# Loading x a second time for the residual sum, with other buffer counts and ranks

## The chip, the cores and the metric

The kernel runs on the 8 cores of one Trainium2 chip, each on two of the 16 sequences; the cores exchange nothing. The metric is the device time in microseconds of the slowest core: 896.63 us before, the median of three runs (893.82 to 898.43). The profile and its trace are of one execution on its slowest core, core 6.

## The reference, cut to what matters

Each core computes, for two sequences of 2048 rows of 1024 float32 values:

```
h   = layernorm(x)                       # over the 1024 values
q, k, v = h @ Wq, h @ Wk, h @ Wv         # 16 heads of 64; 4 key/value heads
q, k = rotary(q), rotary(k)
a   = softmax(causal(q k^T / 8)) v       # 4 query heads share a k/v head
x1  = x + layernorm(a @ Wo + bo)
y   = x1 + layernorm(layernorm(x1) @ Wffn + bffn)   # 1024 x 1024, built from two tensor-train cores
```

## The kernel before, in words

**Tiles and steps.** A tile g (0 to 31, 16 in each sequence) is 128 rows. Its steps, by the names in the plan: `load` (SyncE, x into `xf`), `st1`, `ag1`, `ep1` (VectorE, statistics of x), `r1`, `n1`, `xb` (GpSimd, the normalised bf16 tile), `xtd` (SyncE, a DMA transpose into `xt`), three halves of `qkv` on TensorE, `rot` (VectorE) and `rotp` (GpSimd) for the rotation, `ktd` and `qtd` (SyncE, transposes into the key store `kt` and `qt`), `sq` (ScalarE, squares, for a bound on the scores), `nt` (TensorE, turns the norms), `cb` (VectorE, that bound). Then the attention: for key block by key block a score product `s`, an exponential `exp` on ScalarE of 1024 columns for two groups of heads, and the value products `av`; tile i of a sequence has 2(i + 1) such units, 272 in a sequence. `rec` and `norm` (VectorE) make `ctxs`, `ctd` (SyncE) transposes it, two halves of `wo` follow on TensorE, then `we` (VectorE, into `x1f`), statistics, and `x1`: x1f = x1f * rstd + xf. `x1b` (GpSimd), `x1d` (SyncE) and two halves of `ffn` on TensorE follow, `fe`, statistics, `x2`, `y` (GpSimd, in place in `x1f`) and `yo` (SyncE, the store of y).

**Dense jobs.** A half of `qkv`, `wo` or `ffn` is eight weight steps, each a 64-row matmul on the array's lower rows and one on the upper rows, at the same time and often of two different jobs; some are done as one matmul of 128 rows. So a tile has 48 + 32 + 32 = 112 dense 64-row matmuls. All pass through one line (770).

**The order.** `plan()` steps through a model of the five engines and writes out the order in which each engine and SyncE's queue does its steps; the program follows this order whatever the real times are, each step waiting for its inputs by semaphores. On VectorE, GpSimd and SyncE the first ready step in the order of a rank is taken (SyncE: `ctd` and `x1d` 0; `ktd`, `qtd` and `xtd` 1; `yo` 2; `load` 3). TensorE does scores when a pair of PSUM banks is free, then value products, and dense jobs in what is left. Among the dense jobs that are ready `next_job` takes the one with the smallest g + offset, which is 0 for `qkv`, w for `wo` and f for `ffn`:

```
kn = dict(look=500, early=1, full=1, q=0.0, w=1.6, f=2.8)
...
prio = g + off + nb / n_half - (0.3 if nb else 0)
```

**What holds what.** `xf` has five buffers, and a tile of x stays in its buffer from `load` until the residual sum `x1` (line 1139) has read it; so the load of tile g waits for `x1` of tile g - 5 (line 1454). `qt` has three: `ktd` of tile g waits for the scores of tile g - 3. `x1f` has three: `we` of tile g waits for the store of tile g - 3. `xb`, `xt`, `rot`, `ctxs`, `ctxt`, `x1b` and `x1t` have two each: `norm` of tile g waits for `ctd` of tile g - 2, and that for `wo` of tile g - 4; `x1b` of tile g waits for `x1d` of g - 2, and that for `ffn` of g - 4.

Of the kernel before, what the change touches and what calls it, by code (L numbers as in the profile page):

```python
# [8 lines left out]
ALU = mybir.AluOpType  # L9
AX = mybir.AxisListType  # L10

D = 1024
# [7 lines left out]
KV_SLOTS = 20  # L20
EA_SLOTS = 8
EB_SLOTS = 24
X_BUFS = 5
QT_BUFS = 3
X1_BUFS = 3
DENSE_BANKS = 4
SINGLE_UNTIL = 5

# [57 lines left out]
def plan(knobs=None):  # L86


    kn = dict(look=500, early=1, full=1, q=0.0, w=1.6, f=2.8)
    kn.update(knobs or {})  # L90
    done = {}
    clock = {"PE": 0.0, "DVE": 0.0, "ACT": 0.0, "POOL": 0.0, "SP": 0.0}
# [18 lines left out]
    def first_of_phase(g, j):  # L111
# [25 lines left out]
        "ep3": ("DVE", 2, 110, 150, tiles, lambda g: (("ag3", g), old("r3", g - 1))),  # L137
        "ag4": ("DVE", 2, 130, 205, tiles, lambda g: (("st4", g, 1), old("m4", g - 2))),
        "ep4": ("DVE", 2, 110, 150, tiles, lambda g: (("ag4", g), old("r4", g - 1))),
        "x1": ("DVE", 3, 1200, 1340, tiles, lambda g: (("r2", g), ("we", g, 1), ("x", g))),  # L140
        "x2": ("DVE", 3, 1200, 1340, tiles, lambda g: (("r4", g), ("x1b", g))),
        "st2": ("DVE", 3, 610, 690, halves, lambda g, nb: (("we", g, nb), old("ag2", g - 1))),
        "st3": ("DVE", 3, 610, 690, halves, lambda g, nb: (("x1", g), old("ag3", g - 1))),
# [36 lines left out]
        "x1c": ("DVE", 0, 600, 690, tiles[LAST:], lambda g: (("x1p", g), ("ffn", g - 2, 1))),  # L180
        "yo": ("SP", 2, 420, 3500, most, lambda g: (("y", g),)),
        "load": ("SP", 3, 420, 4000, [(g,) for g in range(2, NTILES)],
                 lambda g: (("x1", g - X_BUFS) if g >= X_BUFS else ("wqd", g - 2),)),
    }

    nxt = {name: 0 for name in side}
# [355 lines left out]
def build_nc():  # L542
# [18 lines left out]
    with contextlib.ExitStack() as st:  # L561
        def sb(name, shape, dt):
            return st.enter_context(nc.sbuf_tensor(name, shape, dt))
# [12 lines left out]
        g1b = sb("g1b", [32, 256], BF16)  # L576
        dlt = sb("dlt", [32, 8], F32)
        xf = [sb(f"xf{k}", [128, D], F32) for k in range(X_BUFS)]
        xb = [sb(f"xb{k}", [128, D], BF16) for k in range(2)]
        xt = [sb(f"xt_s{k}", [128, D], BF16) for k in range(2)]  # L580
        pa = [sb(f"pa{k}", [128, 512], F32) for k in range(3)]
# [64 lines left out]
        s_wl, s_bo, s_bf = sem("wlast_in"), sem("bo_in"), sem("bffn_in")  # L646
        s_wq = [sem(f"wqkv_in{k}") for k in range(3)]
        s_xf = [sem(f"xf_in{k}") for k in range(X_BUFS)]
        s_xt = [sem(f"xt_in{k}") for k in range(2)]
        s_qt = [sem(f"qkt_in{k}") for k in range(QT_BUFS)]  # L650
        s_ct = [sem(f"ctxt_in{k}") for k in range(2)]
# [254 lines left out]
        def _(v):  # L906
# [41 lines left out]
            for ev in order["DVE"]:  # L948
# [155 lines left out]
                elif name == "we":  # L1104
                    nb = ev[2]
                    cs = slice(512 * nb, 512 * nb + 512)
                    if unmet(p_wo[nb], g + 1):
                        v.wait_ge(p_wo[nb], g + 1)
                    if unmet(s_bo, 16):
                        v.wait_ge(s_bo, 16)  # L1110
                    if unmet(s_y[g % X1_BUFS], 16 * (g // X1_BUFS)):
                        v.wait_ge(s_y[g % X1_BUFS], 16 * (g // X1_BUFS))
                    v.tensor_tensor(out=x1f[g % X1_BUFS][:, cs], in0=f32_of(("wo", g, nb)), in1=bob[:, cs],  # L1113
                                    op=ALU.add).then_inc(v_we, 1)
                elif name == "st2":
                    nb = ev[2]
                    if unmet(v_we, 2 * g + nb + 1):
                        v.wait_ge(v_we, 2 * g + nb + 1)
                    if unmet(v_mv2, g):
                        v.wait_ge(v_mv2, g)  # L1120
                    stats(st2, x1f[g % X1_BUFS], nb, v_st2)
                elif name == "ag2":
                    if unmet(v_st2, 2 * (g + 1)):
                        v.wait_ge(v_st2, 2 * (g + 1))
                    if unmet(g_n2, g - 1):
                        v.wait_ge(g_n2, g - 1)
                    v.bn_aggr(out=mv2[g % 2][:], in_=st2[:]).then_inc(v_mv2, 1)
                elif name == "ep2":
                    if unmet(v_mv2, g + 1):
                        v.wait_ge(v_mv2, g + 1)  # L1130
                    if unmet(g_r2, g):
                        v.wait_ge(g_r2, g)
                    add_eps(mv2[g % 2], 1, v_ep2)
                elif name == "x1":
                    if unmet(g_r2, g + 1):
                        v.wait_ge(g_r2, g + 1)
                    if unmet(v_we, 2 * (g + 1)):
                        v.wait_ge(v_we, 2 * (g + 1))
                    v.scalar_tensor_tensor(out=x1f[g % X1_BUFS][:], in0=x1f[g % X1_BUFS][:], scalar=rs2[g % 2][:, 0:1],  # L1139
                                           in1=xf[g % X_BUFS][:], op0=ALU.mult, op1=ALU.add).then_inc(v_x1, 1)  # L1140
                elif name == "st3":
                    nb = ev[2]
                    if unmet(v_x1, g + 1):
                        v.wait_ge(v_x1, g + 1)
                    if unmet(v_mv3, g):
                        v.wait_ge(v_mv3, g)
                    stats(st3, x1f[g % X1_BUFS], nb, v_st3)
                elif name == "ag3":
                    if unmet(v_st3, 2 * (g + 1)):
                        v.wait_ge(v_st3, 2 * (g + 1))  # L1150
                    if unmet(g_x1b, g - 1):
                        v.wait_ge(g_x1b, g - 1)
                    v.bn_aggr(out=mv3[g % 2][:], in_=st3[:]).then_inc(v_mv3, 1)
                elif name == "ep3":
                    if unmet(v_mv3, g + 1):
                        v.wait_ge(v_mv3, g + 1)
                    if unmet(g_r3, g):
                        v.wait_ge(g_r3, g)
                    add_eps(mv3[g % 2], 2, v_ep3)
                elif name == "fe":  # L1160
                    nb = ev[2]
                    if unmet(p_ffn[nb], g + 1):
                        v.wait_ge(p_ffn[nb], g + 1)
                    if unmet(v_x2, g):
                        v.wait_ge(v_x2, g)
                    v.tensor_copy(out=fo[:, 512 * nb:512 * nb + 512], in_=f32_of(("ffn", g, nb))).then_inc(v_fe, 1)  # L1166
                elif name == "st4":
                    nb = ev[2]
                    if unmet(v_mv4, g):
                        v.wait_ge(v_mv4, g)  # L1170
                    if g == LAST:
                        if unmet(p_ffn[nb], g + 1):
                            v.wait_ge(p_ffn[nb], g + 1)
                        v.bn_stats(out=st4[:, 6 * nb:6 * nb + 6], in_=f32_of(("ffn", g, nb))).then_inc(v_st4, 1)
                    else:
                        if unmet(v_fe, 2 * g + nb + 1):
                            v.wait_ge(v_fe, 2 * g + nb + 1)
                        stats(st4, fo, nb, v_st4)
                elif name == "ag4":
                    if unmet(v_st4, 2 * (g + 1)):  # L1180
                        v.wait_ge(v_st4, 2 * (g + 1))
                    if unmet(g_n4, g - 1):
                        v.wait_ge(g_n4, g - 1)
                    v.bn_aggr(out=mv4[g % 2][:], in_=st4[:]).then_inc(v_mv4, 1)
                elif name == "ep4":
                    if unmet(v_mv4, g + 1):
                        v.wait_ge(v_mv4, g + 1)
                    if unmet(g_r4, g):
                        v.wait_ge(g_r4, g)
                    add_eps(mv4[g % 2], 3, v_ep4)  # L1190
                elif name == "x2":
                    if unmet(g_r4, g + 1):
                        v.wait_ge(g_r4, g + 1)
                    if unmet(g_x1b, g + 1):
                        v.wait_ge(g_x1b, g + 1)
                    if g == LAST:
                        for nb in range(2):
                            cs = slice(512 * nb, 512 * nb + 512)
                            v.scalar_tensor_tensor(out=x1f[g % X1_BUFS][:, cs], in0=f32_of(("ffn", g, nb)),
                                                   scalar=rs4[g % 2][:, 0:1], in1=x1f[g % X1_BUFS][:, cs],  # L1200
                                                   op0=ALU.mult, op1=ALU.add).then_inc(v_x2, 1)
                    else:
                        v.scalar_tensor_tensor(out=x1f[g % X1_BUFS][:], in0=fo[:], scalar=rs4[g % 2][:, 0:1],
                                               in1=x1f[g % X1_BUFS][:], op0=ALU.mult, op1=ALU.add).then_inc(v_x2, 1)
# [226 lines left out]
        def _(s):  # L1431
# [16 lines left out]
            for ev in order["SP"]:  # L1448
                what, g = ev[:2]
                sq, i = divmod(g, NT)  # L1450
                if what == "load":
                    if g >= X_BUFS:
                        if unmet(v_x1, g - X_BUFS + 1):
                            s.wait_ge(v_x1, g - X_BUFS + 1)
                    else:
                        if unmet(s_wq[g - 2], 16 * 2):
                            s.wait_ge(s_wq[g - 2], 16 * 2)
                    s.dma_start(out=xf[g % X_BUFS][:], in_=x_d[sq, i * 128:(i + 1) * 128, :]).then_inc(s_xf[g % X_BUFS], 16)
                elif what == "xtd":
                    if unmet(g_xb, g + 1):  # L1460
                        s.wait_ge(g_xb, g + 1)
# [109 lines left out]
```

## Time and profile before

| | |
|---|---|
| median of three runs | 896.63 us |
| profiled execution | 898.52 us, span of its slowest core 897.0 us |
| spans of the eight cores | 886.9 to 897.0 us |
| TensorE matmuls busy | 790.5 us (88%) |
| VectorE, ScalarE, GpSimd busy | 587.2 (65%), 623.5 (70%), 527.4 us (59%) |
| DMA traffic | 75.84 MB; HBM read 29.33 MB, written 16.78 MB |

Busy time is the time in which an engine had an instruction in work; matmuls overlap each other, and the granted TensorE clock is given as a share of full speed (2.4 GHz; half of it is 1.2 GHz). PEld is the load of weights into TensorE, one for each matmul.

### The profile page before, as it was taken

How to read it: one execution, taken by the hardware profiler on the slowest of the kernel's cores; microseconds unless marked ns; L12 is line 12 of the kernel's file. 1: busy time of each engine (PE TensorE's matmuls, PEld its weight loads, DVE VectorE, ACT ScalarE, POOL GpSimd, SP SyncE). 2: the span in 40 equal slices, each digit the busy share in tenths (PEclk: the TensorE clock that was granted, in tenths of full speed). 3: DMA queues.
4: the chain of work that ended last, by engine and by line, in shares of the span. 5: the costliest groups of instructions: out<-in, count | busy, mean ns of one | idle time of the engine just before them, and what ended most of it. 6: DMA issues, size and time to landing. Idle time of an engine off the chain costs nothing.

```text
span 897.0 us, 26920 instructions; the slowest of 8 cores (886.9 to 897.0 us)
## 1 busy us (share of the span) xinstructions
PE 790.5 (88%) x9023; PEld 421.9 (47%) x9078; DVE 587.2 (65%) x1352; ACT 623.5 (70%) x683; POOL 527.4 (59%) x752
## 2 busy tenths in 40 slices
PE   2399888989999999989899698999998999998885
PEld 2144444434544555545454344544645555554542
DVE  6778777797675766436468959778765766533533
ACT  2026448338998899899885342866988999988840
POOL 5487676678564756345366777769656655423212
PEclk9799899999999999989999999999999999977988
DMA  9954444445242442131334534345334332211101
GB/s 166 200 88 65 96 77 111 106 98 99 79 106 64 99 98 75 50 75 52 72 71 103 104 92 122 99 84 125 81 81 99 87 87 40 72 25 37 37 14 47
DMA packets 151173, 75.84 MB, mean 85 GB/s; under 512 B 137920, under 2 KB 141152, under 8 KB 151040
## 3 DMA queue, kind: packets, MB, share of 16 engines
q1 hardware_dynamic: 146304, 67.92, 33.1%
q0 software_dynamic: 4736, 6.21, 4.5%
q8 instruction: 76, 1.25, 0.6%
q14 instruction: 57, 0.47, 0.2%
HBM read 29.33 MB, written 16.78 MB: 51 GB/s over the span
## 4 chain that ended last, share of the span: by engine, by line
PE 51%; issue 13%; DVE 11%; POOL 9%; DMA 7%; ACT 7%; DVEq 1%; ACTq 0%; POOLq 0%; SPq 0%
PE dn_ps L770 28%; PE dn_ps L899 10%; PE s_ps L877 10%; ACT e_s L1263 5%; POOL rot L1337 4%; DMA wqkv_s<-wqkv 2%; DMA xf<-x 2%; DVE st L943 2%; DMA ctxt<-ctxs 1%; DVE pb L1050 1%; ACT sqs L1236 1%; PE s_ps L770 1%; DVE x1f L1139 1%; DVE pa L1048 1%; PE dn_ps L860 1%
## 5 line engine op out<-in xcount | busy, mean ns | idle before, releaser
L1263 ACT ACTIVATE e_s<-s_ps,cbias 128x1024 bf16<-128x1024 f32 x544 | 567.3, 1114 | 118.7 <-PE s_ps L877 116.8
L770 PE MATMUL dn_ps<-wqkv_s,xt_s 64*128 64x512 bf16 (+1 forms) x1298 | 257.5, 385 | 20.3 <-DVE wqkv_s L959 13.3
L877 PE MATMUL s_ps<-qt_s,kt_s 64*128 64x512 bf16 x1088 | 219.6, 395 | 12.0 <-ACT e_s L1263 10.6
L899 PEld LDWEIGHTS dn_ps<-v_s,e_s 128*128 128x128 bf16 x4244 | 153.9, 99 | 108.3 <-issue 105.8
L899 PE MATMUL dn_ps<-v_s,e_s 128*128 128x65 bf16 x4244 | 186.6, 196 | 15.5 <-ACT e_s L1263 9.5
L770 PE MATMUL dn_ps<-wffn_s,x1t 64*128 64x512 bf16 (+1 forms) x947 | 190.4, 397 | 4.4 <-DMA x1t<-x1b 2.0
L770 PE MATMUL dn_ps<-wo_s,ctxt 64*128 64x512 bf16 (+1 forms) x903 | 182.2, 389 | 8.5 <-DMA ctxt<-ctxs 5.3
L770 PEld LDWEIGHTS dn_ps<-wqkv_s,xt_s 64*128 64x128 bf16 (+1 forms) x1324 | 94.8, 96 | 90.0 <-issue 38.9
L1345 POOL TENSOR_SCALAR_AFFINE_SELECT e_s<-e_s 128x512 bf16<-128x512 bf16 x128 | 80.4, 652 | 58.5 <-ACT e_s L1263 58.2
L1337 POOL TENSOR_TENSOR rot<-pa,pb 128x256 bf16<-128x256 f32 (+1 forms) x96 | 73.2, 762 | 63.6 <-DVE pb L1050 62.8
L1236 ACT ACTIVATE sqs<-rot 128x1024 bf16<-128x1024 bf16 x32 | 33.7, 1054 | 109.0 <-POOL rot L1337 108.8
L877 PEld LDWEIGHTS s_ps<-qt_s,kt_s 64*128 64x128 bf16 x1088 | 61.7, 94 | 94.1 <-issue 75.3
L770 PEld LDWEIGHTS dn_ps<-wffn_s,x1t 64*128 64x128 bf16 (+1 forms) x958 | 70.4, 98 | 54.8 <-issue 21.4
L770 PEld LDWEIGHTS dn_ps<-wo_s,ctxt 64*128 64x128 bf16 (+1 forms) x917 | 69.1, 96 | 55.0 <-issue 21.8
L943 DVE BATCH_NORM_STATS2 st<-x1f 128x6 f32<-128x512 f32 x128 | 85.1, 682 | 2.8
L1166 DVE COPY fo<-dn_ps 128x512 f32<-128x512 f32 x61 | 41.0, 684 | 65.1 <-PE dn_ps L770 64.7
L1113 DVE TENSOR_TENSOR x1f<-dn_ps,bob 128x512 f32<-128x512 f32 x61 | 41.3, 686 | 52.2 <-PE dn_ps L770 51.7
L1337 POOL TENSOR_TENSOR rot<-pb,pa 128x256 bf16<-128x256 f32 (+1 forms) x96 | 74.5, 776 | 0.0
L1048 DVE TENSOR_TENSOR pa<-dn_ps,cos_s 128x512 f32<-128x512 f32 (+1 forms) x91 | 53.8, 591 | 19.4 <-PE dn_ps L770 18.6
L1382 POOL TENSOR_TENSOR rs<-ve,power 128x1 f32<-128x1 f32 x32 | 17.6, 550 | 70.1 <-DVE ve L946 70.1
L1139 DVE SCALAR_TENSOR_TENSOR x1f<-x1f,rs,xf 128x1024 f32<-128x1024 f32 x32 | 42.3, 1322 | 21.8 <-POOL rs L1368 21.6
L1050 DVE TENSOR_TENSOR pb<-dn_ps,sin_s 128x512 f32<-128x512 f32 (+1 forms) x91 | 53.6, 589 | 0.0
(100 smaller groups left out, 769.3 us busy)
## 6 DMA issues: line engine op xcount, KB each, us to landing
xf<-x SPq DMA_DIRECT2D x32, 512.0 KB, 3.7
y<-x1f SPq DMA_DIRECT2D x31, 512.0 KB, 2.8
wqkv_s<-wqkv POOLq DMA_DIRECT2D x6, 512.0 KB, 21.9
wo_s<-wo POOLq DMA_DIRECT2D x2, 1024.0 KB, 22.8
bob<-bo POOLq DMA_DIRECT2D x1, 512.0 KB, 13.0
y<-x1f SPq DMA_DIRECT2D x2, 256.0 KB, 2.1
ctxt<-ctxs SPq DMA_TRANSPOSE x31, 3.1
x1t<-x1b SPq DMA_TRANSPOSE x31, 3.1
```

What stands on the lines that cost most here:

```text
L770: mm = t.matmul(f32_of(job), src, w[rows, m * width + nb * 512:m * width + (nb + 1) * 512], start=start, stop=stop, tile_position=(at, 0))
L877: mm = t.matmul(ps[:, o + 512 * b:o + 512 * b + 512], ktv[rows, H, kv_slot(g, blk)], qt[g % QT_BUFS][rows, 4 * H * 128:(4 * H + 4) * 128], ...
L899: mm = t.matmul(ps[:, o + h * 65:o + (h + 1) * 65], esb[:, es + h * 128:es + (h + 1) * 128], vsb[:, at:at + 65], start=(idx == 0 and h == ...
L943: v.bn_stats(out=dst[:, 6 * nb:6 * nb + 6], in_=src[:, 512 * nb:512 * nb + 512]).then_inc(out_sem, 1)
L1048: v.tensor_tensor(out=bass.AP(pa[q % 3], 0, [[512, 128], [64, w], [2, 32], [1, 2]]), in0=src, in1=bass.AP(cost, i * 32, [[512, 128], [0, w ...
L1050: v.tensor_tensor(out=bass.AP(pb[q % 3], 0, [[512, 128], [64, w], [2, 32], [1, 2]]), in0=src, in1=bass.AP(sint, i * 32, [[512, 128], [0, w ...
L1113: v.tensor_tensor(out=x1f[g % X1_BUFS][:, cs], in0=f32_of(("wo", g, nb)), in1=bob[:, cs], op=ALU.add).then_inc(v_we, 1)
L1139: v.scalar_tensor_tensor(out=x1f[g % X1_BUFS][:], in0=x1f[g % X1_BUFS][:], scalar=rs2[g % 2][:, 0:1], in1=xf[g % X_BUFS][:], op0=ALU.mult, ...
L1236: a.activation(out=sqs[:], in_=rot[g % 2][:, 0:1024], func=AF.Square, accum_out=qkp[g % 2][:, 0:1]).then_inc(a_sq, 1)
L1263: a.activation(out=bass.AP(esb, ea, [[E_WIDTH, 128], [eb - ea, 2], [1, 512]]), in_=bass.AP(ps, o, [[2048, 128], [512, 2], [1, 512]]), func ...
L1337: op = p.tensor_tensor(out=out, in0=in0, in1=in1, op=ALU.subtract)
L1345: p.affine_select(out=esb[:, es:es + 512], in_=esb[:, es:es + 512], pattern=[[0, 4], [1, 128]], compare_op=ALU.is_ge, fill=zero, base=0, c ...
```

## The change

Every tile of x is loaded twice. The first load goes into one of two `xf` buffers, which is free again when `xb` of its tile is written; `load` of tile g waits for `xb` of tile g - 2. The second (`xr`, 512 KB as the first) goes into a single buffer `xr`, which `x1` reads in place of `xf`; it waits for `x1` of tile g - 1 and has rank 4 on SyncE, after all others. `qt` gets four buffers and `x1f` five. The offsets w and f of `wo` and `ffn` go from 1.6 and 2.8 to 4.2 and 6.2. The arithmetic is the same. `plan()` writes a new order from this.

```diff
-X_BUFS = 5
-QT_BUFS = 3
-X1_BUFS = 3
+X_BUFS = 2
+R_BUFS = 1
+QT_BUFS = 4
+X1_BUFS = 5
...
-    kn = dict(look=500, early=1, full=1, q=0.0, w=1.6, f=2.8)
+    kn = dict(look=500, early=1, full=1, q=0.0, w=4.2, f=6.2)
...
-        "x1": ("DVE", 3, 1200, 1340, tiles, lambda g: (("r2", g), ("we", g, 1), ("x", g))),
+        "x1": ("DVE", 3, 1200, 1340, tiles, lambda g: (("r2", g), ("we", g, 1), ("xr", g))),
...
-                 lambda g: (("x1", g - X_BUFS) if g >= X_BUFS else ("wqd", g - 2),)),
+                 lambda g: (("wqd", g - 2) if g < 5 else None, old("xb", g - X_BUFS))),
+        "xr": ("SP", 4, 420, 4000, tiles, lambda g: (("wqd", 2), old("x1", g - R_BUFS))),
...
+        xr = [sb(f"xr{k}", [128, D], F32) for k in range(R_BUFS)]
+        s_xr = [sem(f"xr_in{k}") for k in range(R_BUFS)]
...
+                    if unmet(s_xr[g % R_BUFS], 16 * (g // R_BUFS + 1)):
+                        v.wait_ge(s_xr[g % R_BUFS], 16 * (g // R_BUFS + 1))
                     v.scalar_tensor_tensor(out=x1f[g % X1_BUFS][:], in0=x1f[g % X1_BUFS][:], scalar=rs2[g % 2][:, 0:1],
-                                           in1=xf[g % X_BUFS][:], op0=ALU.mult, op1=ALU.add).then_inc(v_x1, 1)
+                                           in1=xr[g % R_BUFS][:], op0=ALU.mult, op1=ALU.add).then_inc(v_x1, 1)
...
-                    if g >= X_BUFS:
-                        if unmet(v_x1, g - X_BUFS + 1):
-                            s.wait_ge(v_x1, g - X_BUFS + 1)
-                    else:
+                    if g < 5:
                         if unmet(s_wq[g - 2], 16 * 2):
                             s.wait_ge(s_wq[g - 2], 16 * 2)
+                    if g >= X_BUFS:
+                        if unmet(g_xb, g - X_BUFS + 1):
+                            s.wait_ge(g_xb, g - X_BUFS + 1)
                     s.dma_start(out=xf[g % X_BUFS][:], in_=x_d[sq, i * 128:(i + 1) * 128, :]).then_inc(s_xf[g % X_BUFS], 16)
+                elif what == "xr":
+                    if unmet(s_wq[2], 16 * 2):
+                        s.wait_ge(s_wq[2], 16 * 2)
+                    if g >= R_BUFS:
+                        if unmet(v_x1, g - R_BUFS + 1):
+                            s.wait_ge(v_x1, g - R_BUFS + 1)
+                    s.dma_start(out=xr[g % R_BUFS][:], in_=x_d[sq, i * 128:(i + 1) * 128, :]).then_inc(s_xr[g % R_BUFS], 16)
```

## Rows read from the trace of the kernel before

**Rows 1.** Spans and clocks of the cores: the slowest core.
```profile
core 6: 897.0 us, clock 0.949
```

**Rows 2.** Page, part 1: busy us (share of the span) x instructions.
```profile
PE 790.5 (88%) x9023; PEld 421.9 (47%) x9078; DVE 587.2 (65%) x1352; ACT 623.5 (70%) x683; POOL 527.4 (59%) x752
```

**Rows 3.** Windows, all engines: us, length, busy us, clock, DMA share, GB/s.
```profile
80.00:140.00 60.00, 53.19 (x504) 26.23 (x506) 45.69 (x112) 33.09 (x36) 42.15 (x62) 0.91 0.48 91
...
240.00:463.00 223.00, 208.35 (x2583) 115.22 (x2595) 133.42 (x307) 198.72 (x211) 120.89 (x173) 0.96 0.32 77
...
380.00:460.00 80.00, 72.89 (x877) 41.04 (x880) 41.57 (x93) 71.69 (x75) 37.98 (x54) 0.91 0.27 63
...
480.00:560.00 80.00, 66.40 (x635) 33.49 (x635) 65.44 (x151) 31.33 (x39) 56.40 (x82) 0.96 0.45 106
...
625.00:865.00 240.00, 223.45 (x2776) 124.82 (x2785) 130.18 (x299) 217.31 (x228) 118.32 (x168) 0.94 0.27 64
...
780.00:865.00 85.00, 74.45 (x868) 40.38 (x866) 29.40 (x66) 75.72 (x73) 23.06 (x31) 0.82 0.13 36
```

**Rows 4.** Chain that ended last: start us, us, what.
```profile
372.63 1.58 PE dn_ps L899 x48
...
501.17 1.73 PE dn_ps L770 x16
```

**Rows 5.** Windows, dense matmuls (L770) alone: PE and PEld busy us (x), clock.
```profile
380.00:460.00 80.00, 37.95 (x233) 15.16 (x238) 0.91 0.27 63
...
480.00:560.00 80.00, 54.63 (x389) 23.66 (x389) 0.96 0.45 106
...
580.00:780.00 200.00, 121.79 (x862) 49.32 (x873) 1.00 0.37 84
...
780.00:865.00 85.00, 26.19 (x156) 10.68 (x157) 0.82 0.13 36
```

**Rows 6.** Windows, score matmuls (L877) alone: PE and PEld busy us (x), clock.
```profile
380.00:460.00 80.00, 28.22 (x134) 7.86 (x134) 0.91 0.27 63
...
480.00:560.00 80.00, 9.48 (x46) 2.79 (x46) 0.96 0.45 106
...
580.00:780.00 200.00, 58.52 (x308) 16.90 (x306) 1.00 0.37 84
...
780.00:865.00 85.00, 32.81 (x142) 8.25 (x142) 0.82 0.13 36
```

**Rows 7.** Windows, value matmuls (L899) alone: PE and PEld busy us (x), clock.
```profile
380.00:460.00 80.00, 23.30 (x506) 19.08 (x504) 0.91 0.27 63
...
480.00:560.00 80.00, 8.72 (x192) 6.81 (x192) 0.96 0.45 106
...
580.00:780.00 200.00, 50.33 (x1224) 42.80 (x1225) 1.00 0.37 84
...
780.00:865.00 85.00, 28.79 (x570) 22.36 (x567) 0.82 0.13 36
```

**Rows 8.** Waits of SyncE's queue: us in total, times, longest us.
```profile
SPq L1454 <- DVE x1f L1139: 125.8, 27, 12.2
```

**Rows 9.** Timeline, 485 to 523 us: start, us, engine, operation, idleness before.
```profile
485.97 1.29 DVE L1139 SCALAR_TENSOR_TENSOR x1f<-x1f,rs,xf 128x1024 f32<-128x1024 f32 x1
...
487.33 0.34 SPq L1458 DMA_DIRECT2D xf<-x  x1
...
516.10 0.66 PE L860 MATMUL dn_ps<-eyef,qkp 128*128 128x128 f32 x2 [6.76 <-ACT sqs L1240]
...
521.67 1.11 ACT L1263 ACTIVATE e_s<-s_ps,cbias 128x1024 bf16<-128x1024 f32 x1 [5.82 <-PE s_ps L877]
```

**Rows 10.** Page, parts 3 and 6; landing of the ctx transposes (L1489).
```profile
HBM read 29.33 MB, written 16.78 MB: 51 GB/s over the span
...
xf<-x SPq DMA_DIRECT2D x32, 512.0 KB, 3.7
...
DMA to landing us min/median/max: 3.0/3.1/5.3
```

## The prediction

> **What bounds the kernel now.** I read the spans of the cores first [rows 1]: the slowest core takes 897.0 us, and the sum below is made against the profiled execution's own 898.5 us, 1.9 us above the median of 896.6 us. The page's first part [rows 2] has TensorE busy for 790.5 us (88%) and ScalarE for 623.5 us, so TensorE is the first suspect. But the share is an average over four stages: each of the two sequences has light tiles (few key blocks, tile 0 to 8) and heavy ones (9 to 15). In the heavy stages, 240 to 463 us and 625 to 865 us [rows 3], ScalarE is busy 198.7 of 223 us and 217.3 of 240 us: both engines are near their limit. In the light ones ScalarE has time left, and what counts is how soon TensorE can give it the scores of the next tile.
>
> A busy TensorE isn't a useful one, so I count its work. In the chain [rows 4] 16 dense matmuls of 64 rows take 1.73 us (0.108 each) and 48 value matmuls 1.58 us (0.033 each); a score matmul has the form of a dense one and is taken at 0.108. The weight loads in a stretch times these durations are its useful time [rows 5 to 7]. From 580 to 780 us: 873 x 0.108 + 306 x 0.108 + 1225 x 0.033 = 168 of 200 us, 0.84. That's my measure of a well fed TensorE here. The other stretches: 480 to 560 us, 42.0 + 5.0 + 6.3 = 53.3 of 80 (0.67); 380 to 460 us, 25.7 + 14.5 + 16.6 = 56.8 of 80 (0.71); 780 to 865 us, 17.0 + 15.3 + 18.7 = 51.0 of 85 (0.60). (The few 128-row matmuls are counted at half; that understates 480 to 560 by two or three us.) Brought to 0.84 these three could take 13.9, 10.4 and 20.4 us more work. A fourth thin stretch, 80 to 140 us, has TensorE busy 53.2 of 60 us at a granted clock of 0.91 and ScalarE only 33.1 us [rows 3]; I put its room at 10 us, 60/80 of the like one at 480 us.
>
> By busy time alone 480 to 560 us shows 66.4 of 80 us [rows 3] (83%), against 93% for 625 to 865 us. The Trainium skill ("Perfetto Trace Analysis", Identifying the Most-Contended Engine) says that matmul busy share is no good measure of how near TensorE is to its limit. By the busy shares this hole would be worth 8 us (10% of 80), by the counts 13.9; the trace agrees with the page.
>
> **Why the light stretches are thin.** SyncE's queue waits 27 times, 125.8 us in all, for the residual sum at the x load [rows 8]: each load of tile g from 5 on stands until x1 of tile g-5 is done. At the second sequence's start this decides [rows 9]: x1 of tile 15 starts at 485.97 us, the load of tile 20 is issued at 487.33, the norms of its projections reach TensorE at 516.10 after 6.8 us of idleness, and ScalarE gets its first scores at 521.67 after 5.8 us. So one tile needs 34 us from its load to its first scores, and the load of tile 20 was issued only when the scores of the tile before were all but used up.
>
> **The change, part by part.**
> 1. *Loads.* xf(g) is free when xb(g-2) is written, so loads run as far ahead as the projections do, and no longer hang on wo. The chain of rows 9 then begins at xb(18), a projection of two tiles earlier. What is late next is the k/q slot: with four slots tile g's transpose waits for the scores of tile g-4, one tile more of lead. This should fill most, not all, of the two light holes: two thirds of 13.9 + 10 = 16 us gained. Nothing of it: if TensorE is short anyway, 0; all of it: 24.
> 2. *Ranks and x1 buffers.* wo's rank goes from 1.6 to 4.2 tiles behind the projections, ffn's from 2.8 to 6.2. Where more is ready than TensorE can do (the light tiles), scores come first and wo and ffn pile up. The pile is held by the buffers: x1 has two more (3 to 5), so ffn can lie two tiles further back, 2 x 32 x 0.108 = 6.9 us, and wo about one, 3.5 us. One tile of projections is made earlier instead, 48 x 0.108 = 5.2 us. Net 5.2 us of TensorE work moves out of each light stage, into the thin ends of the heavy ones (room 10.4 and 20.4 us). Gained 2 x 5.2 = 10 us. From below 0 (the pile is paid back at the same rate), from above the whole room, 31.
> 3. *The second load.* 32 issues of 0.34 us on SyncE [rows 9] and 16.8 MB more of reads beside 29.33 MB read and 16.78 MB written [rows 10]: the 11 us of issue are hidden in a queue that stood for over 125 us. Each xr load lands in about 3.7 us [rows 10]; x1(g) now waits for it, and with one buffer it starts only when x1(g-1) is done. That chain, 3.7 + 1.3 us, hangs behind wo, which the ranks have made non-urgent; its cover is gone only if tiles of wo follow each other in under 5 us, and two halves of wo alone take 3.5 us and ffn as much. Beside it a transpose may be held up: those of ctx land in 3.1 us, the slowest in 5.3 [rows 10], so 2.2 us for a collision. The trace has no stretch with both loads. From below 0; from above one collision in four tiles on the path in all 32, 8 x 2.2 = 18 us. The loads already there land at their median beside transposes, so I am nearer the low end: 3 us lost.
> 4. *Order on SyncE.* The xr wait is new for what stands behind it: the xt, k and q transposes of the next tiles. In place of the 27 waits for x1(g-5) there are 31 for x1(g-1). The planner ranks xr last (4), so it's issued when x1(g-1) is thought done. I take 0, and price the other case below.
>
> Sum: 898.5 - 16 - 10 + 3 = 875.5, less 1.9 to the median, 873.6. I give 873 us.
>
> **The rivals.**
> A. *As computed*, 858 to 888 us, 0.46.
> B. *All room is filled*: 898.5 - 13.9 - 10 - 10.4 - 20.4 + 0 = 844, or 842 at the median, and from there up to 858. For it: granted clock 0.82 from 780 to 865 us and 0.91 from 380 to 460 [rows 3]; a fed TensorE keeps full clock, which I did not count. Against: 5.2 us of pile can't fill 20. 0.12.
> C. *The pile is carried to the end.* ScalarE ends at 865 us and some 32 us follow it; if two tiles of ffn and one of wo are then still open, 10 us come on top of the 873.6: 884. Against: from 780 us TensorE has 20 us free. Chance 0.16 (882 to 891).
> D. *Nothing.* TensorE is 88% busy and its work is the same; the holes only move, and the heavy stages are bound by ScalarE (its 217.3 busy us of 240 leave 23). 896, 0.09.
> E. *The other side: SyncE stands at xr.* The queue keeps a written order. If x1(g-1) is later than the planner thought, every transpose behind stands with it, and in a light tile scores wait for that. The measured wait at the x load is 125.8/27 = 4.7 us. It turns the gain of 23 us into a loss from 5 tiles on; half of the 18 light tiles give 9 x 4.7 = 42 us, 873.6 + 42 = 916; with 7 tiles 906. For it: wo is put off on purpose, so x1(g-1) comes nearer to the moment when its successor's load is wanted. Against: xr hangs on its own predecessor, and the lead gives slack. 0.13.
> F. *Contention.* If the transposes of a light tile's chain (xt, k, q) all land in 5.3 rather than 3.1 us, a tile loses 6.6 us and from 4 tiles on the gain is gone; 6 tiles give 40 us, 914. For it: 46 MB becomes 63. Against: a DMA share of 0.48 in the worst of these stretches [rows 3]. 0.04. The Trainium skill ("DMA: Bandwidth & Descriptors", Latency and other measured facts) puts HBM access latency at 0.2 us on average and 2 us at high load; at 1.8 us more for each of three transfers in six tiles, an estimate from that page is 32 us lost. No row here shows that load.
>
> **How the numbers follow.** Faster by over 0.5% (about what a measurement of this kernel can tell from no change): A, B and C, 0.74. Within 0.5%: D, 0.09. Slower: E and F, 0.17. The range, 848 to 903, leaves out the lower half of B and most of E and F, under 0.2. The likeliest case alone has 858 to 888.
>
> **What would show it.** Step 1: ScalarE's idleness before the first scores of the second sequence's tiles 19 to 22 shrinks from 5.8 us to one or two; xb runs two tiles ahead; no wait of the x load for x1. Step 2: more dense weight loads from 780 us to the end of ScalarE's work than the 157 before [rows 5], x1 and x2 of tiles 4 to 8 later against the exps, granted clock over 0.9 there. Step 3: landings of 3.7 and 3.1 us as now. Step 4: short waits for x1(g-1) in SyncE's queue, with no transposes long ready behind them. I'm wrong if the light stages (60 to 240 and 463 to 625 us) don't shorten, or if what they gain is lost between 625 us and the end, where ScalarE alone needs 217 of 240 us.

## The result and the profile after

The changed kernel takes 834.6 us (median of 4 runs) against 897.2 for the kernel before in the same session; the ratio is 0.929 (95% interval 0.925 to 0.934), so 63 us are gone. Times in us are medians of all runs; a ratio leaves out the runs in which the cores of one half of the chip had a lower granted clock and took longer than the others (here one of four, 856.9 us). I had given 873 us and a range of 848 to 903 us: the direction was right, the size was far too small, and the time lies outside the range. The profiled execution took 835.8 us.

The slowest core's span and clock, against [rows 1]:

```profile
core 3: 834.2 us, clock 0.968
```

Busy time of the engines (page, part 1), against [rows 2]. The work is the same, yet TensorE is busy 32 us less; how much of that is clock and how much is a half of the array that stood empty is counted after the experiments.

```profile
PE 758.1 (91%) x9173; PEld 413.5 (50%) x9173; DVE 590.8 (71%) x1352; ACT 621.6 (75%) x683; POOL 507.2 (61%) x752
```

Now the stages. Their borders are the first exps of tiles 0, 9, 16 and 24 and the last exp: before at 65, 240, 463, 625 and 863 us, after at 70, 216, 444, 565 and 796 us. All engines, after (columns as in [rows 3]; the heavy stages before stand there):

```profile
70.00:216.00 146.00, 136.01 (x1549) 72.77 (x1547) 111.83 (x286) 105.22 (x118) 107.77 (x165) 0.95 0.55 124
...
216.00:444.00 228.00, 218.04 (x2828) 120.35 (x2826) 158.84 (x360) 203.89 (x224) 136.66 (x201) 1.00 0.47 108
...
444.00:565.00 121.00, 114.68 (x1380) 65.39 (x1376) 104.60 (x261) 85.39 (x96) 95.81 (x145) 0.99 0.65 136
...
565.00:796.00 231.00, 224.36 (x2892) 123.33 (x2891) 148.99 (x322) 213.83 (x224) 118.54 (x175) 0.98 0.34 88
```

The light stages shrink from 175 to 146 us and from 162 to 121 us; the heavy ones go from 223 to 228 and from 238 to 231. TensorE's granted clock in the heavy stages rises from 0.96 and 0.94 to 1.00 and 0.98.

Dense matmuls alone, the changed kernel (the number behind the PEld time counts the weight loads; the last row is a well fed stretch):

```profile
70.00:216.00 146.00, 93.07 (x673) 38.07 (x671) 0.95 0.55 124
...
216.00:444.00 228.00, 139.38 (x1014) 55.15 (x1014) 1.00 0.47 108
...
444.00:565.00 121.00, 83.48 (x616) 37.46 (x612) 0.99 0.65 136
...
565.00:796.00 231.00, 134.66 (x923) 51.25 (x923) 0.98 0.34 88
...
600.00:740.00 140.00, 85.16 (x619) 33.49 (x621) 1.00 0.36 90
```

and the kernel before:

```profile
65.00:240.00 175.00, 117.51 (x788) 46.59 (x800) 0.96 0.45 92
...
240.00:463.00 223.00, 119.26 (x777) 46.76 (x789) 0.96 0.32 77
...
463.00:625.00 162.00, 107.36 (x751) 44.46 (x758) 0.97 0.43 101
...
625.00:863.00 238.00, 117.21 (x796) 48.54 (x806) 0.94 0.28 64
```

Score matmuls, then value matmuls, after:

```profile
70.00:216.00 146.00, 36.60 (x180) 10.48 (x180) 0.95 0.55 124
...
216.00:444.00 228.00, 69.37 (x366) 20.02 (x364) 1.00 0.47 108
...
444.00:565.00 121.00, 28.08 (x144) 8.06 (x144) 0.99 0.65 136
...
565.00:796.00 231.00, 76.36 (x400) 21.92 (x400) 0.98 0.34 88
...
600.00:740.00 140.00, 45.11 (x242) 13.28 (x242) 1.00 0.36 90
```

```profile
70.00:216.00 146.00, 30.38 (x680) 25.59 (x680) 0.95 0.55 124
...
216.00:444.00 228.00, 56.46 (x1428) 49.15 (x1428) 1.00 0.47 108
...
444.00:565.00 121.00, 23.49 (x608) 20.77 (x608) 0.99 0.65 136
...
565.00:796.00 231.00, 65.01 (x1557) 54.52 (x1556) 0.98 0.34 88
...
600.00:740.00 140.00, 38.72 (x967) 33.16 (x963) 1.00 0.36 90
```

These counts are what to read. Of the dense loads 63, 44, 54 and 28 before and 19, 26, 18 and 31 after, stage by stage, are of 128 rows (the groups by form in the same windows), and count as two of 64. So counted, the light stages go from 863 to 690 and from 812 to 630 dense matmuls, the heavy ones from 833 to 1040 and from 834 to 954 (the first: 789 + 44). 173 and 182 have left the light stages, at 0.108 us each 18.7 and 19.7 us (some 20 of the 173 are now done before the stage begins). About half of them, 81 and 93, are ffn, whose weight loads alone are 207, 235, 220 and 285 before, stage by stage, and 131, 290, 120 and 384 after (17, 9, 1 and 7 before and 12, 16, 8 and 12 after of them of 128 rows).

In all four stages TensorE's useful share has risen. For the kernel before, the same windows have 180, 364, 146 and 396 score loads and 676, 1428, 648 and 1531 value loads. In the durations of the prediction the share was 0.77, 0.79, 0.77 and 0.77 before and is 0.80, 0.87, 0.86 and 0.86 after (third stage after: (630 + 144) x 0.108 + 608 x 0.033 = 103.7 of 121 us). From 600 to 740 us it is (621 + 242) x 0.108 + 963 x 0.033 = 125 of 140 us, 0.89 (128-row matmuls counted once, as in the prediction's 0.84). Counted so, no stretch of 140 us of the kernel before comes over 0.85.

Tile 20 again, which stood in [rows 9]: its load, x1 of tile 15, and its first scores on ScalarE.

```profile
320.57 0.33 SPq L1464 DMA_DIRECT2D xf<-x  x1
...
471.47 1.54 DVE L1145 SCALAR_TENSOR_TENSOR x1f<-x1f,rs,xr 128x1024 f32<-128x1024 f32 x1
...
486.82 1.11 ACT L1269 ACTIVATE e_s<-s_ps,cbias 128x1024 bf16<-128x1024 f32 x1 [1.11 <-PE s_ps L881]
```

The load is issued 151 us before x1 of tile 15, where before it came just after; the scores follow after 1.1 us of idleness in place of 5.8. Not every tile gains so: the first scores of tile 21 come after 3.2 us of idleness, and before after none. The waits of SyncE's queue, against [rows 8]: line 1470 is the new wait of the second load for x1, line 1463 that of the first load for xb.

```profile
SPq L1470 <- DVE x1f L1145: 63.2, 23, 10.9
...
SPq L1463 <- POOL xb L1316: 25.9, 12, 8.7
```

The page's traffic and landing times, against [rows 10], and VectorE's waits for x:

```profile
HBM read 46.11 MB, written 16.78 MB: 75 GB/s over the span
...
xf<-x SPq DMA_DIRECT2D x32, 512.0 KB, 5.0
...
xr<-x SPq DMA_DIRECT2D x32, 512.0 KB, 4.2
...
ctxt<-ctxs SPq DMA_TRANSPOSE x31, 3.4
```

```profile
DVE st L947 <- DMA xf<-x: 22.0, 12, 5.1
```

Before, VectorE waited 16.3 us for x, 9 times. In the chain that ended last, landings of x take 2.0% of the span before and 5.1% (some 43 us) after, five of its seven pieces over 4 us in the light stages: the first load stands on the path there.

### The profile page after: what moved, and what is told of

Read it like the earlier page. It is cut to its first block, busy times and chain, and to the rows that moved or that the text cites. A ratio compares the mean times of both kernels' runs of the same rounds, so it can differ in the third digit from the quotient of the medians.

```text
span 834.2 us, 27243 instructions; the slowest of 8 cores (824.5 to 834.2 us)
## 1 busy us (share of the span) xinstructions
PE 758.1 (91%) x9173; PEld 413.5 (50%) x9173; DVE 590.8 (71%) x1352; ACT 621.6 (75%) x683; POOL 507.2 (61%) x752
## 4 chain that ended last, share of the span: by engine, by line
PE 58%; issue 9%; DVE 9%; DMA 9%; POOL 8%; ACT 4%; SPq 2%; DVEq 0%; POOLq 0%; ACTq 0%
PE dn_ps L774 32%; PE dn_ps L903 12%; PE s_ps L881 12%; DMA xf<-x 5%; ACT e_s L1269 3%; POOL rot L1343 3%; DMA wqkv_s<-wqkv 2%; DVE st L947 2%; DVE x1f L1145 1%; POOL e_s L1351 1%; DVE pb L1054 1%; DMA ctxt<-ctxs 1%; POOL xb L1316 1%; PE dn_ps L864 1%; DVE pa L1052 1%
## 5 line engine op out<-in xcount | busy, mean ns | idle before, releaser
L774 PE MATMUL dn_ps<-wqkv_s,xt_s 64*128 64x512 bf16 (+1 forms) x1427 | 305.5, 385 | 16.6 <-DVE wqkv_s L963 13.4
L774 PE MATMUL dn_ps<-wo_s,ctxt 64*128 64x512 bf16 (+1 forms) x910 | 228.6, 382 | 2.0 <-DMA ctxt<-ctxs 0.7
L881 PE MATMUL s_ps<-qt_s,kt_s 64*128 64x512 bf16 x1088 | 211.2, 384 | 7.0 <-ACT e_s L1269 4.9
L774 PE MATMUL dn_ps<-wffn_s,x1t 64*128 64x512 bf16 (+1 forms) x960 | 211.0, 386 | 1.0 <-DVE x1f L1117 0.4
L903 PEld LDWEIGHTS dn_ps<-v_s,e_s 128*128 128x128 bf16 x4180 | 146.8, 98 | 82.9 <-issue 80.7
L903 PE MATMUL dn_ps<-v_s,e_s 128*128 128x65 bf16 x4180 | 171.8, 195 | 14.2 <-DVE pb L1054 3.9
L774 PEld LDWEIGHTS dn_ps<-wqkv_s,xt_s 64*128 64x128 bf16 (+1 forms) x1427 | 109.8, 96 | 87.7 <-issue 29.6
L774 PEld LDWEIGHTS dn_ps<-wo_s,ctxt 64*128 64x128 bf16 (+1 forms) x910 | 80.6, 95 | 45.0 <-issue 12.0
L1145 DVE SCALAR_TENSOR_TENSOR x1f<-x1f,rs,xr 128x1024 f32<-128x1024 f32 x32 | 46.7, 1458 | 17.9 <-POOL rs L1374 17.9
L947 DVE BATCH_NORM_STATS2 st<-xf 128x6 f32<-128x512 f32 x64 | 42.5, 677 | 22.2 <-DMA xf<-x 22.0
```

The lines of the kernel that those rows point to most:

```text
L774: mm = t.matmul(f32_of(job), src, w[rows, m * width + nb * 512:m * width + (nb + 1) * 512], start=start, stop=stop, tile_position=(at, 0))
L881: mm = t.matmul(ps[:, o + 512 * b:o + 512 * b + 512], ktv[rows, H, kv_slot(g, blk)], qt[g % QT_BUFS][rows, 4 * H * 128:(4 * H + 4) * 128], ...
L903: mm = t.matmul(ps[:, o + h * 65:o + (h + 1) * 65], esb[:, es + h * 128:es + (h + 1) * 128], vsb[:, at:at + 65], start=(idx == 0 and h == ...
L947: v.bn_stats(out=dst[:, 6 * nb:6 * nb + 6], in_=src[:, 512 * nb:512 * nb + 512]).then_inc(out_sem, 1)
```

## The experiments

All are the changed kernel with one edit, but for the first, and are timed against the kernel before on their own chip. Ratios are with their 95% intervals; where a kernel was measured twice, both stand.

**Ranks alone, on the kernel before.**

```diff
-    kn = dict(look=500, early=1, full=1, q=0.0, w=1.6, f=2.8)
+    kn = dict(look=500, early=1, full=1, q=0.0, w=4.2, f=6.2)
```

> The kernel before with the new ranks alone (w 4.2, f 6.2), all buffers and the single load as they were. Theory L (the freed load is what counts): the load of tile g still waits for x1 of tile g-5, and x1 now comes later, so no gain: 890 to 905 us. Theory P (the pile of put-off wo and ffn is what counts, and ranks make it): 870 to 885 us.

Measured: 891.7 us, 0.994 (0.992 to 0.996). Nearly Theory L's answer: the ranks alone bring 0.6%. But they do put work off. Dense matmuls in its four stages and behind the last exp:

```profile
66.00:222.00 156.00, 101.41 (x645) 39.04 (x641) 0.96 0.43 85
...
222.00:452.00 230.00, 129.80 (x873) 50.29 (x873) 0.96 0.35 79
...
452.00:603.00 151.00, 104.58 (x717) 46.89 (x715) 0.97 0.49 102
...
603.00:844.00 241.00, 135.69 (x889) 48.06 (x889) 0.97 0.32 72
...
844.00:889.00 45.00, 13.69 (x60) 5.33 (x58) 0.85 0.13 41
```

With its 128-row matmuls (55, 39, 52 and 46) counted as two these are 696, 912, 767 and 935: 167 have left the first light stage, almost as many as in the full change, and 45 the second. The light stages shrink by 19 and 11 us, but the heavy ones and the end behind them grow by 7, 3 and 11 us, and the useful shares are 0.76, 0.80, 0.79 and 0.81, far from 0.87 and 0.86. So work moved out of a light stage isn't yet time gained.

**Old ranks in the changed kernel.**

```diff
-w=4.2, f=6.2
+w=1.6, f=2.8
```

> The changed kernel with the old ranks (w 1.6, f 2.8): second load and all new buffers stay. L: most of the 62 us is kept, 840 to 855 us. P: without ranks nothing piles up, at most a third is kept, 875 to 890 us.

Measured: 875.7 us, 0.977 (0.974 to 0.980). Theory P's answer: a third is kept. 41 us hang on the ranks once the loads and buffers are changed, against 6 us without that; and the freed load with all the new buffers brings 2.3% (21 us) at the old ranks.

**Three x1f buffers.**

```diff
-X1_BUFS = 5
+X1_BUFS = 3
```

> The changed kernel with three x1f buffers in place of five. L: 835 to 845 us. P: the pile has no room for ffn, 855 to 875 us.

Measured: 860.1 us, 0.957 (0.954 to 0.961). Dense matmuls alone in its second heavy stage and after it:

```profile
567.00:804.00 237.00, 128.02 (x826) 45.59 (x822) 0.97 0.33 81
...
804.00:856.00 52.00, 22.53 (x106) 8.74 (x106) 0.88 0.24 72
```

After the last exp (804 us) 106 dense loads are still open and take until 856 us; in the changed kernel the stretch behind the last exp is 38 us long, with 52. With three buffers the put-off work isn't paid back in time and stands at the end. That was rival C, in a kernel that lacks the buffers.

**Three q buffers.**

```diff
-QT_BUFS = 4
+QT_BUFS = 3
```

> The changed kernel with three q buffers in place of four, so one tile less of lead for the projections. If lead at the queries counts (my step 1): 845 to 855 us. If x1 and loads do all: 833 to 840 us.

Measured: 841.0 us, 0.935 (0.930 to 0.941). Between the two answers; the intervals touch that of the full change (0.925 to 0.934). The fourth buffer is worth some 5 us, which the intervals don't tell from nothing.

**The first load tied to x1 again.**

```diff
+                    if g >= 5:
+                        if unmet(v_x1, g - 5 + 1):
+                            s.wait_ge(v_x1, g - 5 + 1)
```

(the same condition in the plan's entry for `load`)

> The changed kernel in which the first load of tile g waits for x1 of tile g-5 as well, as before; ranks, buffers and second load as changed. Theory J (the parts work only jointly: wo can be put off only if the loads don't hang on x1): most of the gain goes, 870 to 890 us. If the pile and the x1 buffers were enough: 835 to 850 us.

Measured: 901.8 us, 1.005 (1.004 to 1.007): not most of the gain but all of it, and a little more. In its second light stage (447 to 613 us, 166 us long) ScalarE waits for the rotation of late projections, once for 24.9 us, and for scores 47.5 us in all:

```profile
ACT e_s L1269 <- PE s_ps L881: 47.5, 37, 7.8
...
ACT sqs L1242 <- POOL rot L1343: 30.7, 3, 24.9
```

**The second load alone.**

```diff
-QT_BUFS = 4
-X1_BUFS = 5
+QT_BUFS = 3
+X1_BUFS = 3
...
-w=4.2, f=6.2
+w=1.6, f=2.8
```

> The second load and the two xf buffers alone: ranks 1.6 and 2.8, three q and three x1f buffers as before. My step 1 said 16 us less 3 for the load: 880 to 886 us. Theory J, with wo and ffn still ranked close behind the projections: the freed load alone brings less than 10 us, 888 to 897 us.

Measured: 897.0 us, 1.000 (0.998 to 1.003). My step 1 had given the freed loads 16 us by themselves, though with the fourth q buffer, which this run leaves out. Its windows, all engines, on core 3 (891.6 us, about the median of its eight cores):

```profile
69.00:248.00 179.00, 163.22 (x1739) 83.28 (x1735) 140.76 (x341) 113.61 (x130) 131.02 (x194) 0.95 0.58 124
...
472.00:594.00 122.00, 113.32 (x1352) 60.04 (x1349) 97.05 (x245) 83.25 (x92) 88.00 (x128) 0.97 0.53 123
...
594.00:859.00 265.00, 245.33 (x2927) 127.71 (x2923) 155.87 (x342) 213.30 (x225) 135.02 (x189) 0.96 0.34 83
...
594.00:725.00 131.00, 127.60 (x1495) 63.95 (x1491) 100.09 (x216) 92.74 (x101) 85.93 (x120) 1.00 0.47 106
```

The second light stage does shrink, from 162 to 122 us. But the next stage takes 265 us in place of 238. In its first 131 us, those of tiles 24 to 27, TensorE is busy for 127.6 and ScalarE for only 92.7, and waits:

```profile
ACT e_s L1269 <- PE s_ps L881: 15.2, 13, 6.3
...
ACT sqs L1242 <- POOL rot L1343: 12.1, 2, 10.2
...
ACT e_s L1269 <- DVE cbias L1085: 10.3, 1, 10.3
```

TensorE is busy there with wo and ffn that had stayed behind (weight loads of wo, then of ffn, in these 131 us):

```profile
594.00:725.00 131.00, 16.21 (x210) 1.00 0.47 106
...
594.00:725.00 131.00, 14.79 (x212) 1.00 0.47 106
```

That is 422 for four tiles, whose own share would be 4 x 64 = 256. At the old ranks a wo that lies over 1.6 tiles behind the next projection goes ahead of it, and an ffn over 2.8, so a pile is paid back at once, and ScalarE waits for scores in the very stage where it needs all its time. In the changed kernel the same four tiles take 99 us, with 273 such weight loads (and in the kernel before 103 us), and ScalarE loses 6.8 us of them:

```profile
ACT e_s L1269 <- PE s_ps L881: 6.8, 8, 1.2
```

**Which of the two ranks.**

```diff
-w=4.2, f=6.2
+w=4.2, f=2.8      # e14
+w=1.6, f=6.2      # e15
+w=2.9, f=4.5      # e13
+w=4.4, f=5.2      # e12
```

> The changed kernel with w 4.2 but f 2.8: only wo is ranked back. My step 2 gave wo 3.5 us and ffn 6.9 us of put-off work for each sequence, so of the 40 us between the old ranks (876) and the new (835) two thirds should be lost: 860 to 865 us. Theory W (wo is what piles up, as ffn can't be ready before its wo): nearly all is kept, 835 to 845 us.

> The changed kernel with w 1.6 but f 6.2: only ffn is ranked back. Step 2: two thirds of the gain of the ranks are kept, 845 to 852 us. Theory W: little is kept, 862 to 876 us.

Measured: wo alone put off 842.3 us, 0.938 (0.934 to 0.941), Theory W's answer; ffn alone 856.2 us, 0.951 (0.944 to 0.958), between the two answers (the three runs that the ratio counts have 849.9, 851.1 and 861.3 us). From the old ranks at 0.977 wo brings 3.9 points and ffn 2.6, both together 4.5 to 4.8. Each alone does over half of it, wo more; so my two thirds for ffn and one for wo don't hold, and "little" for ffn doesn't either. They overlap, as a tile whose wo is late has a late ffn anyway.

> The changed kernel with offsets half way between old and new (w 2.9, f 4.5). Theory of the fed TensorE (the larger the pile that stands ready when ScalarE becomes the limit, the better TensorE's useful share in the heavy stages): between the 876 us of the old ranks and the 835 of the new, 845 to 860 us, with useful shares of the heavy stages between. If any put-off will do: 832 to 840 us.

> The changed kernel with w 4.4 and f 5.2: wo a little further back, ffn one tile less. If ffn's rank is what makes the pile: 842 to 850 us. If ffn is held by its buffers and by wo's own lateness anyway: 832 to 838 us, the same as the changed kernel.

> Offsets 4.4 and 5.2 again, beside the changed kernel. If ffn's rank matters little once wo is put off: within 2 us of it. If less put-off ffn is better: 3 us or more below.

Measured: half way 862.1 us, 0.961 (0.959 to 0.963), a little slower than I had expected of it; 4.4 and 5.2 gave 831.6 us, 0.927 (0.924 to 0.929), and the second time 0.929 (0.925 to 0.932), beside 0.932 (0.929 to 0.935) of the changed kernel measured with it. The useful shares of the heavy stages at half way lie between, as the theory wanted: 0.83 and 0.80 on its core 7. But the time doesn't simply follow the put-off: half way (2.9 and 4.5) is slower than either rank put off alone, 0.961 against 0.938 and 0.951. Each pair of offsets makes `plan()` write another order, and which property of the order costs half way its time no run shows. Around the ranks of the change it is flat; the few us by which 4.4 and 5.2 lie ahead are not told apart.

> The changed kernel as it is, to stand beside the others of this call. All theories: 0.927 to 0.932 of the kernel before, some 832 to 836 us.

Measured: 835.7 us, 0.932 (0.929 to 0.935).

**Four x1f buffers.**

```diff
-X1_BUFS = 5
+X1_BUFS = 4
```

> The changed kernel with four x1f buffers. If the x1f buffers set the pile as step 2 said, the loss lies half way between five (835) and three (860): 845 to 850 us. If the fourth is enough: 834 to 840 us.

Measured: 835.5 us, 0.929 (0.925 to 0.933), the same as with five. The fifth buffer brings nothing that could be told.

**Half a tile of x loaded a third time.**

```diff
+                    if g:
+                        s.wait_ge(s_dm, 16 * g)
+                    s.dma_start(out=extra[:], in_=x_d[sq, i * 128:(i + 1) * 128, 0:512]).then_inc(s_dm, 16)
                     s.dma_start(out=xr[g % R_BUFS][:], in_=x_d[sq, i * 128:(i + 1) * 128, :]).then_inc(s_xr[g % R_BUFS], 16)
```

> The changed kernel with half a tile of x (256 KB) loaded once more ahead of each second load, into a buffer that nobody reads; traffic as great again as half the second load's. If the second load costs what I took (3 us, or up to 18): 836 to 844 us. If it is wholly hidden: 833 to 836 us, though x lands later.

> The kernel with half a tile of x loaded once more, again, beside the changed kernel. If half a second load costs 1.5 us as I took (3 us for a whole one): 1 to 2 us over the changed kernel. If the 6 us seen between two calls are real: 5 to 7 us over.

Measured: 840.7 us, 0.936 (0.931 to 0.940), and 839.8 us, 0.936 (0.932 to 0.939) beside 0.932 (0.929 to 0.935). About 0.4%, 3 us for half a second load, and the intervals overlap: nothing, or a few us. Its landings the second time (the changed kernel beside it had 4.6, 3.9 and 3.4 us):

```profile
xf<-x SPq DMA_DIRECT2D x32, 512.0 KB, 5.1
...
xr<-x SPq DMA_DIRECT2D x32, 512.0 KB, 5.0
...
ctxt<-ctxs SPq DMA_TRANSPOSE x31, 3.4
```

## Why the prediction was wrong

**What bounds the kernel.** Right in kind: light stages starved, ScalarE near its limit in the heavy ones, room at 380 to 460 and from 780 us. Wrong in the figure on which all room rested, 0.84 as the share of a well fed TensorE: it came from the kernel before, which was itself held back, and 0.89 is reached after. Rival B, all room filled to that level, gave 842 to 844 us with a chance of 0.12, and even it lies above the 834.6.

**Step 1, the loads.** The freed load does what I said to tile 20 (though before, when its load was issued, it was the scores of tile 18 that were used up; the first of tile 19 came at 489.91 us). But the 16 us that I booked for it don't come by themselves: with three q and three x1f buffers at the old ranks it brings nothing (1.000, 0.998 to 1.003), since what the light stage gains is lost in the next. With all the new buffers it brings 2.3% at the old ranks; which of the buffers does that no run shows. And yet it is needed: with the load tied to x1 again all 63 us are gone. I had added the parts up, and they don't add: ranks alone 0.6%, second load alone nothing, load and buffers 2.3%, all together 7.1%.

**Step 2, ranks and x1 buffers.** This is the step that failed. It booked 10 us for the ranks and x1f buffers; with the loads and buffers changed the ranks alone are worth 41 us (875.7 against 834.6). The first thing wrong is the sum "Net 5.2 us of TensorE work moves out of each light stage", 48 dense matmuls; 173 and 182 did. Summed up to the end of the second light stage, 22.0 tiles of wo and 18.0 of ffn were done, against 23.0 and 21.5 before, and 26.4 of the projections against 26.1. So wo lay one tile further back, as the step said; ffn 3.5 tiles, not two; the projections were hardly further ahead there, where I had charged 5.2 us for a whole tile. But at the end of the first sequence they were ahead by 20.6 tiles to 19.1, and these 1.5 tiles (some 74 matmuls) are work of the second light stage that the heavy one before it took. The step had the lead as a cost to the pile; it is a second way to move work. The sign that I gave for the step is there, larger than it could be by its sum: in the last 85 us before the last exp stand 259 dense weight loads against 157, at a granted clock of 0.95 against 0.82. The size read off the x1f buffers is denied by a run too: with four of them the time is the same as with five, with three it is some 3% longer.

The second is where the gain lies. I had the moved work fill "the thin ends of the heavy ones"; it filled these stages throughout: 207 matmuls or 22 us more in the first, which grew by 5 us, and 120 or 13 us more in the second, which shrank by 7. By stages, from the shares: at the old 0.77 the light stages with their new work would last 151 and 135 us (before 175 and 162) and last 146 and 121; the heavy ones at 0.79 and 0.77 would last 251 and 256 us and last 228 and 231. The better share so brings 5 + 14 us in the light stages and 23 + 25 us in the heavy ones. So most of the gain is a better share in the heavy stages, which the step held to be full but for their ends. The amount moved isn't the cause by itself either: the ranks alone moved 167 and 45 matmuls at nearly the old shares, and gained 0.6%.

What the better share consists of can be counted in the trace of each kernel's slowest core. TensorE's idle time, the span less its busy time, falls from 106.5 to 76.1 us. The clock that isn't granted, (1 - 0.949) x 897 = 46 us and (1 - 0.968) x 834 = 27 us, falls by 19 us. And the time in which a single 64-row matmul (dense or score) was in work, with the array's other half empty, falls from 34 to 15 us, if each is taken at 0.216 us from its start (twice the 0.108, and twice that again at half clock); half of it is given away, so 10 us less. All eight cores have 34 or 35 us of it before and 15 or 16 after. Together the three make 59 us, with some overlap, of the 63 that are gone. This says where the time went, not which of the three draws the others along; no run changes one by itself. The run with half-way ranks comes nearest: its core 6 has 12 us with one half empty and a clock of 0.967, as good as the changed kernel, but TensorE is idle there for 100.7 us and the core takes 859.0.

**Step 3, the second load.** 3 us were booked. The landings did lengthen (x from 3.7 to 5.0 us, the second load 4.2, ctx from 3.1 to 3.4), which I had not expected of the first load. VectorE waits 22.0 us for x, 16.3 before, and the chain has some 43 us in landings of x against 18, so they aren't all hidden. The half tile loaded a third time costs some 3 us; in proportion a whole second load would cost 6, an estimate, and by the intervals anything from nothing to some 15.

**Step 4 and the rivals.** The wait of the second load for x1 is there, 23 times and 63.2 us, the longest 10.9: longer than "short waits". The kernel is 63 us faster with them, so E did not come, nor F; what they cost by themselves, with a second `xr` buffer for instance, no run shows. C came only with three x1f buffers. D, "the holes only move", is what happened to the second load alone. B had the direction of what came, with a fed TensorE and its full clock, at a chance of 0.12.

## What to carry to other kernels

Where two engines take turns at being the bound, ask what work can be put off from the one stage into the other, and look at ranks, buffers and loads together: here the second load alone brought nothing, the ranks alone 0.6%, and all together 7% (the buffers alone were not run). Don't add up such parts one by one, and don't take a ceiling from a stretch of the same starved kernel. Count the instructions of each stage and from them TensorE's useful share: the busy shares hid the gain (88% and 91%), and the number of moved instructions alone would have promised it to the ranks, which did not bring it.

## What was not expected of the hardware

Plain loads and stores of 512 KB and the transposes are issued from one queue. With 32 loads more, the first x loads landed in 5.0 us in place of 3.7 (4.6 in a second trace of the changed kernel) and the transposes of ctx in 3.4 in place of 3.1; with half a tile of x more still, the second load went from 3.9 or 4.2 us to 5.0 and the transposes stayed at 3.4. So the large loads got longer and the transposes, on which the path to the scores hangs, hardly did. That the large loads hold each other up is the likely reason; no run spaces them apart to show it.
